# Attention stage: projection work spread in thirds over the slots, residual in place in PSUM, projection bias as a matmul row, one normalisation per head

**Profile.** How to read it: one execution, slowest core, us unless ns; L and a number is a source line. 1 busy time by engine, 2 the same in 40 slices (tenths; PEclk the granted TensorE clock), 3 DMA queues, 4 the chain that set the end, 5 groups by cost and what they waited for, 6 DMA issues and landing times. The chain is left out here.

```text
span 3017.5 us, 54043 instructions
## 1 busy us (share of the span) xinstructions
PE 2705.1 (90%) x19896; PEld 1420.8 (47%) x19896; DVE 2004.3 (66%) x3238; ACT 1086.4 (36%) x1943; POOL 1246.0 (41%) x728
## 2 busy tenths in 40 slices
PE   8678989779888889887776999999999999999997
PEld 5344555445554545544433444444444444444443
DVE  2449988699878988799976745533655445534554
ACT  1344645456554655545543312111112111211211
POOL 0127767677777777787761012100310012100310
PEclk7789999799999999998877999999999999999999
DMA  6022000210012100120005310010001000010001
GB/s 253 2 79 63 21 19 23 79 52 22 20 57 70 28 22 19 49 85 21 18 5 180 116 49 1 36 36 1 8 8 64 1 1 8 36 36 1 8 8 63
DMA packets 48837, 125.55 MB, mean 42 GB/s; under 512 B 9224, under 2 KB 9352, under 8 KB 43164
## 3 DMA queue, kind: packets, MB, share of 16 engines
q1 hardware_dynamic: 48576, 122.02, 12.5%
HBM read 75.70 MB, written 21.05 MB: 32 GB/s over the span
## 5 line engine op out<-in xcount | busy, mean ns | idle before, releaser
L815 POOL TENSOR_TENSOR p_lo<-p 128x1024 f16<-128x1024 f32 x512 | 975.6, 1923 | 439.9 <-ACT p L741 439.6
L901 DVE TENSOR_REDUCE half_max<-s_max 128x1 f32<-128x512 f32 x1024 | 666.5, 686 | 151.5 <-PE s_max L563 138.8
L741 ACT ACTIVATE p<-s_exp 128x512 f32<-128x512 f32 x1024 | 558.7, 602 | 549.5 <-PE s_exp L583 546.1
L563 PE MATMUL s_max<-k_st,q_st 96*128 96x512 f16 x1024 | 423.9, 418 | 119.9 <-DVE half_max L901 100.0
L1221 ACT ACTIVATE fr<-hid,cols 128x512 f32<-128x512 f32 x256 | 175.9, 687 | 967.2 <-PE hid L1171 965.3
L1304 DVE CAST a_hi<-fr 128x512 f16<-128x512 f32 x256 | 123.1, 481 | 567.4 <-ACT fr L1221 562.5
L1272 POOL TENSOR_TENSOR frstd<-fvar_eps,minus_half 128x4 f32<-128x4 f32 x25 | 25.5, 1022 | 1081.5 <-DVE fvar_eps L1334 1081.5
L1171 PE MATMUL hid<-fh_hi,wf_hi 128*128 128x512 f16 x1024 | 389.3, 380 | 6.6 <-DVE fh_lo L1306 6.6
L1171 PE MATMUL hid<-fh_lo,wf_hi 128*128 128x512 bf16 x1024 | 389.4, 380 | 0.0
L1171 PE MATMUL hid<-fh_hi,wf_lo 128*128 128x512 f16 x1024 | 389.2, 380 | 0.0
L1186 PE MATMUL acc<-wf_hi,a_hi 128*128 128x512 f16 x1024 | 388.1, 379 | 0.0
(11 more groups left out here) (159 smaller groups left out, 3543.8 us busy)
## 6 DMA issues: line engine op xcount, KB each, us to landing
stage<-in_ada SPq DMA_DIRECT2D x12, 1024.0 KB, 8.3
xr<-in_x SPq DMA_DIRECT2D x40, 256.0 KB, 3.5
x_dram<-xr SPq DMA_DIRECT2D x40, 256.0 KB, 2.4
fx<-x_dram SPq DMA_DIRECT2D x10, 1024.0 KB, 4.8
fgates<-in_w SPq DMA_DIRECT2D x10, 1024.0 KB, 4.9
xt<-in_x SPq DMA_DIRECT2D x8, 1024.0 KB, 10.4
q_st<-qk_hi SPq DMA_DIRECT2D x128, 64.0 KB, 2.0
k_st<-qk_hi SPq DMA_DIRECT2D x128, 64.0 KB, 2.0
```

Of the source, the lines that this page charges most:

```text
L563: nc.tensor.matmul(s_max[s % 3][:], q[0:STACK, i * P:(i + 1) * P], k[0:STACK, j * TILE:(j + 1) * TILE], start=True, stop=True).then_inc(sm ...
L741: nc.scalar.activation(p32[r % RING][:, i % 2, :], s_exp[i % 2][:], ACT.Exp, scale=SCALE).then_inc(exp_done, 1)
L815: nc.gpsimd.tensor_tensor(p_lo[r % RING][:].rearrange("p c n -> p (c n)"), flat, flat.bitcast(BF16)[:, 1::2], ALU.subtract).then_inc(lo_po ...
L901: nc.vector.reduce_max(half_max[:, e, s // 2, s % 2:s % 2 + 1], s_max[s % 3][:], AX_X).then_inc(sm_free, 1)
```

**Old kernel.**

| | before |
|---|---|
| median of 3 runs | 3014.74 us (3011.25 to 3014.99) |
| profiled execution, its own time / its span | 3019.26 us / 3017.5 us |
| busy share of PE, DVE, ACT, POOL over the span | 90%, 66%, 36%, 41% |
| first and last `raw` copy (attention windows) | 218.2 us and 1566.0 us |
| POOL `p_lo` (L815) | 512 times, mean 1923 ns |
| DVE `half_max` (L901) | 1024 times, mean 686 ns |
| a 128x512 fp16 matmul of the feed-forward part (L1171) | mean 380 ns as recorded |
| DVE `o_rows` (L920), shortest, median, longest | 291, 294, 1801 ns |
| POOL bias addition to `xr` (L801) | 40 times, median 1267 ns |

**Computes.**

```python
# x (4, 1024, 512), H = 16 heads of 32, one conditioning row per batch element
h = layernorm(x, g1, be1) * (1.0 + scale_msa) + shift_msa
qkv = (h @ Wqkv + bqkv).reshape(B, L, 3, H, HD)
attn = softmax(einsum('blhd,bmhd->bhlm', q, k) * HD ** -0.5)
out = einsum('bhlm,bmhd->blhd', attn, v).reshape(B, L, D)
x = x + gate_msa * (out @ Wproj + bproj)
# then feed-forward blocks with their own norms and gates: the change touches none of them
```

**Change tried.** The two-part tasks become three-part ones in consecutive slots. The two additions of the residual become: product times gate in place in PSUM, and the sum with x from PSUM. The projection bias is a matmul of a constant 128x128 tile (ones in rows 0 and 32) with a tile that has the bias's high and low part in those rows; GpSimd's addition of the gated bias goes. The two halves of a head's output are normalised by one set of three VectorE instructions, in slot 3 of the next head instead of two sets in slot 7. The negated maxima are written by ScalarE. The scaled x transposes are kept in PSUM in place of `r32`, and the next user of their buffer waits for the low part.

```diff
+            for a in (t["bias_one"], t["bias_row"]):
+                then(nc.vector.memset(a[:], 0.0))
+            for row in (0, 32):
+                then(nc.vector.memset(t["bias_one"][row:row + 1, :], 1.0))
...
+            then(nc.vector.tensor_copy(t["bias_row"][0:1, :], rows4[0:1, R_OUT, :]))
+            then(nc.vector.tensor_tensor(t["bias_row"][32:33, :], rows4[0:1, R_OUT, :], t["bias_row"][0:1, :], ALU.subtract))
...
-    raw = [sb(f"raw{i}", [P, TG, VW], F32) for i in range(2)]
-    o_sum = [sb(f"o_sum{i}", [P, TG, HD], F32) for i in range(2)]
-    inv_l = [sb(f"inv_l{i}", [P, TG], F32) for i in range(2)]
+    raw = sb("raw", [P, 2, TG, VW], F32)
+    o_sum = sb("o_sum", [P, 2, TG, HD], F32)
+    inv_l = sb("inv_l", [P, 2, TG], F32)
     o_rows = sb("o_rows", [P, GPB, D], F32)
-    gate = sb("gate_att", [P, 2, D], F32)
-    gated = [sb(f"gated{i}", [P, D], F32) for i in range(2)]
+    gate = sb("gate_att", [P, D], F32)
...
-    places = {1: [("p", 0), ("p", 1), ("p", 2)], 2: [("p", 3), ("p", 4), ("p", 5)], 3: [("p", 6), ("p", 7)],
-              5: [("qk", 0, 0), ("qk", 4, 0), ("qk", 0, 1)], 6: [("qk", 4, 1), ("qk", 1, 0), ("qk", 5, 0)],
-              7: [("qk", 1, 1)], 8: [("qk", 5, 1)],
-              9: [("v", 0, 0), ("v", 0, 1)], 10: [("qk", 2, 0), ("qk", 6, 0), ("v", 0, 2)],
-              11: [("qk", 2, 1), ("qk", 6, 1)], 12: [("v", 0, 3)],
-              13: [("v", 1, 0), ("v", 1, 1), ("v", 1, 2)], 14: [("v", 1, 3), ("qk", 3, 0), ("qk", 7, 0)],
-              15: [("qk", 3, 1), ("qk", 7, 1)]}
+    PARTS = 3
+    streams = {(1, 0): [("p", n) for n in range(GPB)],
+               (5, 0): [("qk", c, u) for g in (0, 1) for u in range(NT) for c in (g, KC + g)],
+               (8, 3): [("v", 0, j) for j in range(KC)],
+               (10, 0): [("qk", c, u) for u in range(NT) for c in (2, KC + 2)],
+               (12, 3): [("v", 1, j) for j in range(KC)],
+               (14, 0): [("qk", c, u) for u in range(NT) for c in (3, KC + 3)]}
     dense = {}
-    order = []
-    for h in range(H):
-        for r in range(8):
-            if h in (0, 4):
-                dense[h, r] = (("o" if h == 0 else "x", r // 4, r % 4), 0, 1)
-            elif h in places and r % 3 < 2 and r // 3 < len(places[h]):
-                dense[h, r] = (places[h][r // 3], r % 3, 2)
-            if (h, r) in dense and dense[h, r][1] == 0:
-                order.append(dense[h, r][0])
+    for r in range(8):
+        dense[0, r] = (("o", r // 4, r % 4), 0, 1)
+        dense[4, r] = (("x", r // 4, r % 4), 0, 1)
+    for (h, r), tasks in streams.items():
+        for n, task in enumerate(tasks):
+            for part in range(PARTS):
+                at = divmod(8 * h + r + PARTS * n + part, 8)
+                assert at not in dense and at[0] < H
+                dense[at] = (task, part, PARTS)
+    order = [dense[at][0] for at in sorted(dense) if dense[at][1] == 0]
...
-                sp.dma_start(gate[:], dram["gates"][0, bass.ds(b, 1)].rearrange("b k n -> (b k n)")
+                sp.dma_start(gate[:], dram["gates"][0, bass.ds(b, 1), 0].rearrange("b n -> (b n)")
...
+            def terms(part, parts):
+                n = KC * len(SPLIT) // parts
+                for i in range(part * n, part * n + n):
+                    yield i // len(SPLIT), SPLIT[i % len(SPLIT)], i == 0, i == KC * len(SPLIT) - 1
...
+            def projection(out, n, part=0, parts=1):
+                mm = rows_product(out, n, U_PROJ, slice(0, D), part, parts, more=True)
+                if part == parts - 1:
+                    mm = nc.tensor.matmul(out, t["bias_one"][:], t["bias_row"][:], start=False, stop=True)
...
                     if before and before[0] == "p":
-                        pe.wait_ge(gated_done, b * 8 + before[1] + 1)
-                    elif before and before[0] == "x":
-                        pe.wait_ge(bg_hi, b * NSP + sp_at[before] + 3)
+                        pe.wait_ge(x1_ready, b * 8 + before[1] + 1)
                     elif before:
...
-                    for_split(s, bg_hi, src, [(src, h_hi[task[1]][:, task[2], :])], **norm_args(task[2]))
+                    nc.scalar.activation(src, src, ACT.Identity, **norm_args(task[2])).then_inc(x_scaled, 1)
+                    act.wait_ge(x_scaled, b * 8 + KC * task[1] + task[2] + 1)
+                    high_of(bg_hi, [(src, h_hi[task[1]][:, task[2], :])])
...
-                act.wait_ge(o_ready, b * (2 * H) + 2 * h + half + 2 * H - 1)
-                nc.scalar.copy(raw[half][:], pv[:, :, 0:VW]).then_inc(raw_done, 1)
+                if half == 0:
+                    act.wait_ge(o_ready, b * (2 * H) + 2 * h + 2 * H)
+                nc.scalar.copy(raw[:, half], pv[:, :, 0:VW]).then_inc(raw_done, 1)
+            def negate_max(b, h):
+                e = h % 2
+                act.wait_ge(both_done, b * H + h + 1)
+                nc.scalar.mul(neg_max[:, e, :], row_max[:, e, :], -1.0 / M_UNIT).then_inc(max_done, 1)
...
+                            if r == ROW_AT and i % 2 == 0 and (h + 1 < H or not last):
+                                negate_max(b, h + 1)
...
-            def add_bias(b, n):
-                if n == 0:
-                    pool.wait_ge(gate_in, b * 16 + 16)
-                pool.wait_ge(xr_in[n % 4], b * 32 + 16 * (n // 4 + 1))
-                nc.gpsimd.tensor_tensor(xr[n % 4][:], xr[n % 4][:], gate[:, 1, :], ALU.add).then_inc(x_biased, 1)
...
-                if task[0] == "x":
-                    low_of(sp_at[task], bg_lo, norm_low(*task[1:]))
-                elif task[0] == "qk":
...
-            def residual(b, n, product, full, value, free, free_value):
+            def residual(b, n, product, full, value):
+                if n == 0:
+                    dve.wait_ge(gate_in, b * 16 + 16)
                 dve.wait_ge(full, value)
-                nc.vector.tensor_tensor(gated[n % 2][:], product, gate[:, 0, :], ALU.mult).then_inc(free, 1)
-                dve.wait_ge(free, free_value)
-                dve.wait_ge(x_biased, b * 8 + n + 1)
-                nc.vector.tensor_tensor(xr[n % 4][:], gated[n % 2][:], xr[n % 4][:], ALU.add).then_inc(x1_ready, 1)
+                nc.vector.tensor_tensor(product, product, gate[:], ALU.mult).then_inc(gated_done, 1)
+                dve.wait_ge(gated_done, b * 8 + n + 1)
+                dve.wait_ge(xr_in[n % 4], b * 32 + 16 * (n // 4 + 1))
+                nc.vector.tensor_tensor(xr[n % 4][:], product, xr[n % 4][:], ALU.add).then_inc(x1_ready, 1)
...
-                    dve.wait_ge(both_done, b * H + h + 1)
-                    nc.vector.tensor_scalar(neg_max[:, e, :], row_max[:, e, :], -1.0 / M_UNIT, None,
-                                            ALU.mult).then_inc(max_done, 1)
-            def normalise(b, h, half):
-                n = 2 * h + half
-                dve.wait_ge(raw_done, b * (2 * H) + n + 2)
-                nc.vector.reciprocal(inv_l[half][:], raw[half][:, :, VW - 1]).then_inc(inv_done, 1)
-                nc.vector.tensor_tensor(o_sum[half][:], raw[half][:, :, HD:2 * HD], raw[half][:, :, 0:HD],
-                                        ALU.add).then_inc(sum_done, 1)
-                if n == 0:
-                    dve.wait_ge(bg_full, b * NBG + bg_at["o", NT - 1, KC - 1] + 1)
-                dve.wait_ge(inv_done, b * (2 * H) + n + 1)
-                dve.wait_ge(sum_done, b * (2 * H) + n + 1)
-                nc.vector.tensor_tensor(o_rows[:, TG * half:TG * (half + 1), h * HD:(h + 1) * HD], o_sum[half][:],
-                                        inv_l[half][:].unsqueeze(2).to_broadcast([P, TG, HD]),
-                                        ALU.mult).then_inc(o_ready, 1)
+            def normalise(b, h):
+                dve.wait_ge(raw_done, b * (2 * H) + 2 * h + 3)
+                nc.vector.reciprocal(inv_l[:], raw[:, :, :, VW - 1]).then_inc(inv_done, 1)
+                nc.vector.tensor_tensor(o_sum[:], raw[:, :, :, HD:2 * HD], raw[:, :, :, 0:HD], ALU.add).then_inc(sum_done, 1)
+                dve.wait_ge(inv_done, b * H + h + 1)
+                dve.wait_ge(sum_done, b * H + h + 1)
+                nc.vector.tensor_tensor(o_rows[:, :, h * HD:(h + 1) * HD], o_sum[:].rearrange("p u g d -> p (u g) d"),
+                                        inv_l[:].rearrange("p u g -> p (u g)").unsqueeze(2).to_broadcast([P, GPB, HD]),
+                                        ALU.mult).then_inc(o_ready, 2)
...
+                        if r == LAG and h:
+                            normalise(b, h - 1)
...
-                        if r == 7:
-                            if h:
-                                normalise(b, h - 1, 1)
-                            normalise(b, h, 0)
...
```

More of the change, by code:

```diff
@@ L348, in attention @@
     raw_done = sem("raw_done")
+    x_scaled = sem("x_scaled")
     inv_done = sem("inv_done")
@@ L353, in attention @@
     xr_in = [sem(f"xr_in{i}") for i in range(4)]
-    x_biased = sem("x_biased")
     x1_ready = sem("x1_ready")
@@ L365, in attention @@
     r_lo = sem("r_lo")
```

(94 more changed lines are left out.)

**Forecast.** The prediction took VectorE as the limit in the last attention window and TensorE in the three with dense work. It summed 30 + 60 - 20 = 70 us of gain, so 2944 us, range 2895 to 2982 us.

**After the run.** Change in run time: -4.4%.

The kernel after takes 2888.97 us (median of 4 runs, 2875.57 to 2892.36) against 3014.86 us before: ratio 0.9562, 95% interval 0.9523 to 0.9602, or 126 us less. The forecast was 2944 us, and the range ended at 2895.

The account below looks back on a forecast made before the run.

Parts of the forecast that it names:

- The last window: Attention window without dense work, VectorE-limited: 30 us from 12 heads, about 2.5 us each, plus 6 us from heads 0 to 3.
- The dense windows: Three attention windows with dense work, TensorE-limited: waits for the maxima come from VectorE bursts; 18 us gained from each.
- The negation of the maxima: Last attention window: removing VectorE's negation and one of two normalising sets per head leaves 3.5 to 4 of 7.5 us.
- The thirds: Dense work: thirds in every slot replace six matmuls in two slots of three, matching TensorE's load to VectorE's; no separate size.
- The costs: Against the gain: 40 bias matmuls and x buffers waiting for the low part, some 12 + 8 us after overlap.
- The slower case: VectorE's burst in slot 3, among the maxima: TensorE waits 2 us more in 64 heads, about 3050 us; slower: 0.05.

Follow-up runs that it names:

- run 63: Not a run number: 63 counts executions of the negation in the kernel after with the negated maxima on VectorE again, 2950.23 us.

**Why the prediction was wrong.**

The direction was right, and 70 us were forecast where 126 were measured. The main cause of the gain is that TensorE waits less for VectorE's SBUF instructions where one head ends and the next begins, and runs less at 1.2 GHz for it. Over the four attention windows its idle time fell from 218.5 us to 153.5, and its busy time from 1143.2 us to 1064.6. Each such wait had cost twice: its own length, and matmuls at 1.2 GHz behind it. The clock half of it was missing from the sum. (These figures are of the profiled executions, which are 144 us apart; the one of the kernel after was its fastest, at a clock of 0.960 where others had 0.952 to 0.956, so a part of the 144 us is that execution's and not the kernel's.)

- **The last window: right mechanism, price too low.** The forecast took VectorE's normalising and negating, 7.5 us a head, for the limit, expected 3.5 to 4 us less of it and 36 us in all. The sum and the product left of it take 3.1 us a head, and the window lost 45.3 us (316.9 to 271.6). A head of it fell from 19.4 to 15.6 us, down to GpSimd's eight instructions that make the low part of the probabilities (p_lo, 1.92 us each); the forecast had let only 2.5 of 4 us through.
- **The dense windows: the step that failed.** The forecast priced them by the waits alone, 54 us (18 each), less most of 20 us of costs. They lost 98.2 us. TensorE's idle time fell by 37.3 us (143.2 to 105.9), and its busy time by 61.0 us (901.7 to 840.7) with more matmuls in it, as the granted clock rose from 0.93 to 0.98. I had read the clock of 0.85 from the row of the last window and named it, but put no term for it in the sum. That the wait itself brings the lower clock is shown by a run that gave TensorE more to do: the kernel before with 312 matmuls whose results nobody reads put ahead of the waits took 2962.25 us, 57 us less. In heads 8 to 13 of its third window TensorE is as long busy as before (111.9 us) with 48 matmuls more, at a clock of 1.00 in place of 0.92. By the clock records of the trace the four windows had 229 us at 1.2 GHz before and 82 us after. The Trainium skill, "TensorE: Matmul & The Clock Gate", Terms, puts the penalty of throttled time at that time times one minus the clock's share, so half of it at 1.2 GHz; the page's rule gives an estimate of 74 us here. The trace agrees roughly: TensorE's busy time in all four windows fell by 79 us.
- **The negation of the maxima: lumped, and too small.** The forecast counted it only as VectorE time in the last window. It stands on the chain from the last maximum to the next head's scores, and it waits beside GpSimd's p_lo. Putting it alone back on VectorE in the kernel after brought 2950.23 us, 61 us above by the medians and 65 of 132 us by the ratios; its median was 1654 ns for 8 columns where ScalarE takes 201 ns. In that run 63 of its 64 executions took over 200 ns, and each ended 24 to 28 ns after the GpSimd instruction that was running as it began. In the kernel before it had a median of 368 ns; with the normalisation alone changed it was 1613 ns, and with the thirds alone 1794 ns. So each of the two parts alone moved it to where it waits for most of a p_lo. The Trainium skill, "SBUF — State Buffer", Who interferes with whom, says that a VectorE instruction with two SBUF inputs or in a two-port mode waits as a whole for a running GpSimd instruction that reads SBUF. This trace agrees for the first kind: `o_sum` takes 0.25 us at its shortest and 1.97 us at its longest beside p_lo of 1.92 us, and the sum with x takes 1635 ns from two SBUF inputs and 692 ns with one in PSUM.
- **The thirds: right sign, with no size of their own in the forecast.** It expected a better match of TensorE's load. With the old halves put back in the kernel after it took 2940.68 us, 52 us more by the medians and 55 by the ratios, and nearly all of it as clock: TensorE's idle time is 10 us longer, its busy time 51 us, with 194 us at 1.2 GHz. On the kernel before the thirds alone gave only 27 us, and the normalisation alone gave 36 us. These two add up to 63 us, and with the negation moved too the kernel before reached 2887.46 us. Each alone left waits, and most of the time at 1.2 GHz: 204 us with the thirds alone and 182 us with the normalisation alone, of 229; with all three on the kernel before it is 108 us.
- **The costs: there where they were expected, but even on balance.** 12 + 8 us were set against the gain for the bias matmuls and the x buffers. The second did come: the transposes waited 23.5 us more for low parts in the dense windows (17.7 to 41.2), where the forecast had 24 us before overlap. But with residual, bias and scaled x all as before the kernel took 2887.46 us, the same as after within the intervals. There TensorE waits longer for the maxima and their negation instead (49.0 us against 26.4), and heads 1 to 3 of the third window, with the 1.6 us sum with x, take 66.8 us in place of 63.0. So the three edits together come out even; what each costs or gives alone was not tried.
- **The slower case did not come.** It had TensorE wait 2 us more in slot 3 of each head. Over the four windows together TensorE's idle time is lower, not higher (218.5 us before, 153.5 us after).

Left open: head 4 of a dense window, with the transposes of x, became longer, 25.2 to 28.5 us in the third. In the kernel after 8.0 us of its 10.0 us of idle time are the x buffers' wait; with x handled as before it is as long (29.1 us), with other waits. What would shorten it was not tried. Nor was the negation moved alone, so what it is worth on the kernel before is not known.

**What to carry to other kernels.**

Where TensorE is nearly busy but shows a granted clock under 1, price each of its waits twice: the wait, and the matmuls at half clock behind it; look at the start-to-start distance of the matmuls after the wait. A tiny VectorE instruction beside a GpSimd stream can cost nearly a whole GpSimd instruction (1654 ns for 8 columns beside p_lo of 1.92 us), so count such instructions on the chain, not their columns, and give one to ScalarE or read from PSUM. Judge the parts of such a change together: 36 and 27 us alone, 127 us with the third.

**What the hardware showed that I had not expected.**

- 312 matmuls whose results nobody reads made the kernel 57 us faster.
- The amount of idle time does not by itself tell the clock: with the negation back on VectorE, head 4 of a window, with 9.4 us of TensorE idle in 34.0 us, ran at a granted clock of 0.60; the same matmuls with 10.0 us idle in 28.5 us ran at 0.88. What keeps the clock down there is open.
- In the last window with the added matmuls most heads took 15.1 us or 19 to 20 us in turn with the same instructions: the phase between VectorE's burst and GpSimd's p_lo decides it, or so I read it; no run isolates that.
